# Row tiles in the first attention, and the shift rows held in the stacks of the second and third

## The chip, the cores and the metric

The kernel runs on one core of a Trainium2 chip. The metric is the device time of one execution in microseconds. Two runs of the kernel before gave 565.5 and 570.38 us, median 567.94.

## What is computed

Four blocks work one after the other on `x` of 4 x 256 x 128 (4 batches, 256 tokens, 128 features): a transformer block with modulation by a condition (layer 0), a graph attention over the first 20 tokens (layer 1), a block whose norm is scaled by the condition (layer 2), and a causal transformer block (layer 3). Layers 0, 2 and 3 each hold an attention with 16 heads; a head has 64 features in layer 0 and 8 in layers 2 and 3. Cut to that:

```python
def _attention(x, W_qkv, W_out, b_out):              # layer 0, HEADS, DH = 16, 64
    q, k, v = jnp.split(x @ W_qkv, 3, axis=-1)       # each (B, T, 16, 64)
    attn = jnp.einsum('bqhd,bkhd->bhqk', q, k) * DH ** (-0.5)
    attn = jax.nn.softmax(attn, axis=-1)
    out = jnp.einsum('bhqk,bkhd->bqhd', attn, v).reshape(B, T, 1024)
    return out @ W_out + b_out
# layer 2: the same with heads of 8, softmax divided by sqrt(128)
# layer 3: the same with heads of 8 and a causal mask
```

## The kernel before

Features lie on partitions, so `hT0` (layer 0) and `hL` (layers 2, 3) hold a normed batch as 128 features x 256 tokens. "Heavy" work is `gv` (the projections of layer 0) and the attentions, 12 of them in the order of layers, four batches each; "light" work is everything else: norms, output projections, MLPs, layer 1, the q, k, v of layers 2 and 3. `schedule()` (L153) lays both out in steps once, at build time; every engine walks that one list, TensorE through `walk` (L200). An attention takes two ticks a step (i = 0, 1, ...), one in the score half and one in the half of turned scores, values and shift rows.

One head goes through these operations:

- *Scores* (`scores`, L1288; the matmuls L1302, in layer 3 L1306 with a mask): q x k as 256 queries x 256 keys in one PSUM bank, 128 queries on partitions, in bf16. VectorE takes the negative maximum over keys (`negm`, L1019). For each group of 4 heads it splits the maxima into a high and a low bf16 part (`m2`).
- *Shift rows* (`shift_rows`, L1312; matmul L1317): `m2` of a group is transposed into a PSUM bank, ScalarE copies it to SBUF (`mT`, L843).
- *Turned scores* (`scores_t`, L1321): the same product with keys on partitions, each half of 128 keys one matmul (L1343) in f32 for layer 0, and one more (L1346) that adds the row of maxima: `sel` (one-hot rows) x `mT`. The bank is one of two; ScalarE takes the exponential from it (`pt`, L852).
- *Values* (`values`, L1349): layer 0 does two heads in one call (L1368), each in 64 columns of the array, and their sums (L1379) from `pairsum`, which POOL adds (L686). In layers 2 and 3 four heads share a call, and a column of ones in the padded values (`vpad`) gives the sums.

In layer 0, q and k are not formed. The setup multiplies for each head its 64-row Wq and Wk into a 128 x 128 matrix (`a0`, L524, ScalarE copies); `gv` (L1263) forms G = a0 x h, two heads at a time (L1268), then the values (L1277). G is kept in f32 (`gT` in `big`) and, by ScalarE, in bf16 (`gTb` in `room3`); scores are `gTb` x `hTb`, turned scores `hT0` x `gT`, over 128 rows.

In layers 2 and 3, q and k of a head have 8 rows and are split into three bf16 parts; a *stack* holds 9 x 8 = 72 rows of 128, so that one bf16 matmul gives the product of all parts. The parts go to a DRAM scratch (3 transfers), and 18 transfers (L667, SP's queue) bring them back as stacks into `big`. POOL zeroes the rest of the rows once per room (L697). `big` has two rooms, so two attentions can be under way.

The scores, the shift rows, G and V share two PSUM banks in an order fixed at build time (`s_plan`, L223): an entry takes the bank of the one two places before it and waits until that one's reader is done (`wait_s_bank_free`, L615):

```python
def attention(*a):                                   # in s_plan
    for i in range(STEPS):
        if i < H:
            plan.append(("s", U_BASE[a] + i))
        yield
        if mT_step(i) is not None:
            plan.append(("mT", G_BASE[a] + mT_step(i)))
        yield
S_BANK_OF = {key: n % 2 for n, key in enumerate(S_PLAN)}
```

TensorE's body of an attention (after L1398's `values`) is a loop over i: scores of head i, shift rows where `mT_step(i)` names a group (step 4(g+1)+1), turned scores of head i - 6, values from i - 8 on.

## Time and profile before

| | us | of the span |
|---|---|---|
| median of the runs shown (565.5, 570.38) | 567.94 | |
| profiled execution | 563.49 | |
| its span | 561.8 | 100% |
| TensorE matmuls (PE) | 477.4 | 85% |
| TensorE weight loads (PEld) | 333.3 | 59% |
| VectorE (DVE) | 321.5 | 57% |
| ScalarE (ACT) | 284.6 | 51% |
| GpSimd (POOL) | 125.7 | 22% |

The mean granted clock of TensorE is 0.967 of 2.4 GHz. Busy times are sums of durations in which a matmul's own drain is counted, so the distance from one start to the next tells what a matmul costs the engine, not its duration. An f32 matmul shows up as two records. In a timeline row "x4" means that four records in sequence are put together, and the brackets name the idle time ahead of it and what ended it.

### The profile page before, as it was taken

The page shows a single profiled execution, that of the slowest core. Times are in us where ns is not written, and L with a number is a line of the kernel's source. Part 1 is how long each engine was busy: PE and PEld are TensorE (multiplying, and loading weights), DVE is VectorE, ACT ScalarE, POOL GpSimd, SP SyncE. Part 2 cuts the span into 40 slices and gives each one's busy share as a digit, 9 for nine tenths or more (in the row PEclk, how much of TensorE's full clock was granted, in tenths as well). Part 3 has the DMA queues.
Part 4 walks back from the last instruction along what each step waited for, and adds up shares of the span by engine and source line. Part 5 has one row for each costly group of instructions (what it writes and reads, how often), then busy time and mean ns, then how long its engine had stood idle before and what let it go on. Part 6 is the DMA issues. An engine that isn't in the chain of part 4 may idle for free. (4 is left out here: it accounts for less than half of the span.)

```text
span 561.8 us, 9814 instructions
## 1 busy us (share of the span) xinstructions
PE 477.4 (85%) x3468; PEld 333.3 (59%) x3468; DVE 321.5 (57%) x908; ACT 284.6 (51%) x603; POOL 125.7 (22%) x174
## 2 busy tenths in 40 slices
PE   3777989999999999999978869846888969899965
PEld 2653555666676667776656537525555656767653
DVE  1178864345644448543466586637777766666521
ACT  1342345365453745447344845633666556766743
POOL 0451222222532317343380051101010101000000
PEclk9998899999999999999999989978999999999986
DMA  8823300000000000034003500446251616050000
GB/s 215 229 21 32 43 1 1 1 1 1 1 1 1 1 1 1 1 55 59 1 1 56 59 1 2 71 61 76 47 71 48 76 44 74 13 113 13 1 10 9
DMA packets 50623, 21.26 MB, mean 38 GB/s; under 512 B 22864, under 2 KB 49872, under 8 KB 50256
## 3 DMA queue, kind: packets, MB, share of 16 engines
q1 hardware_dynamic: 50576, 20.65, 21.8%
q8 instruction: 28, 0.46, 0.4%
q14 instruction: 19, 0.16, 0.1%
HBM read 16.97 MB, written 3.67 MB: 37 GB/s over the span
## 5 line engine op out<-in xcount | busy, mean ns | idle before, releaser
L852 ACT ACTIVATE pt<-psum 128x512 f32<-128x512 f32 (+1 forms) x192 | 107.4, 561 | 134.0 <-PE psum L1346 87.9
L1019 DVE TENSOR_REDUCE negm<-psum 128x2 f32<-128x512 f32 x128 | 87.3, 684 | 30.9 <-PE psum L1302 30.3
L1346 PE MATMUL psum<-mT,sel 128*128 128x256 bf16 (+1 forms) x384 | 94.7, 264 | 0.0
L686 POOL TENSOR_TENSOR pairsum<-pt 128x256 f32<-128x256 f32 x64 | 47.6, 744 | 163.9 <-ACT pt L852 163.8
L1343 PE MATMUL psum<-big,hT 128*128 128x256 f32 x256 | 75.3, 390 | 0.7 <-ACT mT L843 0.7
L750 POOL TENSOR_SCALAR xb<-xT,mods_all 128x256 f32<-128x256 f32 x24 | 22.1, 924 | 211.1 <-DVE xT L948 210.9
L1343 PE MATMUL psum<-big 128*128 128x256 bf16 (+1 forms) x256 | 62.8, 259 | 5.6 <-ACT mT L843 5.4
L1343 PEld LDWEIGHTS psum<-big,hT 128*128 128x128 f32 x256 | 39.7, 193 | 10.8 <-issue 1.4
L948 DVE SCALAR_TENSOR_TENSOR xT<-psum,mods_all,xb 128x256 f32<-128x256 f32 x20 | 9.7, 484 | 59.5 <-PE psum L1426 32.2
L1346 PEld LDWEIGHTS psum<-mT,sel 128*128 128x128 bf16 x384 | 37.6, 98 | 5.9 <-issue 0.2
L1302 PE MATMUL psum<-big 128*128 128x256 bf16 x128 | 25.5, 284 | 14.0 <-DVE negm L1019 8.8
L1268 PE MATMUL psum<-hT,pt 128*128 128x256 f32 x128 | 35.2, 406 | 1.2 <-ACT hT L814 0.7
L993 DVE COPY big<-psum 128x512 f32<-128x512 f32 x32 | 21.8, 684 | 24.6 <-PE psum L1268 23.7
L1368 PE MATMUL psum<-pt,room 128*64 128x256 f32 x256 | 34.9, 393 | 0.0
L1047 DVE TENSOR_TENSOR oT<-psum,rden 128x256 f32<-128x256 f32 x64 | 26.7, 417 | 14.0 <-ACT rden L868 14.0
L1368 PE MATMUL psum<-pt,vpad 128*32 128x256 f32 (+1 forms) x512 | 32.6, 374 | 1.5 <-DVE oT L1047 1.5
L1343 PEld LDWEIGHTS psum<-big 128*128 128x128 bf16 x256 | 25.1, 98 | 11.7 <-issue 8.7
L1014 DVE TENSOR_REDUCE negm<-psum 128x1 f32<-128x128 f32 x64 | 18.3, 286 | 22.3 <-PE psum L1308 22.1
L1268 PEld LDWEIGHTS psum<-hT,pt 128*128 128x128 f32 x128 | 23.5, 198 | 9.7 <-issue 3.2
L1306 PE MATMUL psum<-big 128*128 128x128 bf16 (+1 forms) x128 | 24.9, 248 | 4.6 <-DMA big<-scratch 1.9
L1302 PE MATMUL psum<-hTb,room 128*128 128x256 bf16 x128 | 24.9, 276 | 4.0 <-DVE big L993 1.5
L1345 PE MATMUL psum<-mask_kq,identb 128*128 128x128 bf16 x128 | 28.0, 219 | 0.0
(181 smaller groups left out, 925.8 us busy)
## 6 DMA issues: line engine op xcount, KB each, us to landing
big<-scratch SPq DMA_DIRECT2D x144, 64.0 KB
scratch<-room SPq DMA_DIRECT2D x24, 128.0 KB, 1.8
adj_s<-adj SPq DMA_DIRECT2D x16, 110.0 KB, 3.8
w0s<-w SPq DMA_DIRECT2D x1, 1536.0 KB, 11.5
w3s<-w SPq DMA_DIRECT2D x1, 1088.0 KB, 13.1
room<-wqk SPq DMA_DIRECT2D x1, 1024.0 KB, 10.3
xT<-x_t SPq DMA_DIRECT2D x4, 128.0 KB, 9.5
w1s<-w SPq DMA_DIRECT2D x1, 512.0 KB, 11.1
```

Of the source, the lines that this page charges most:

```text
L686: nc.gpsimd.tensor_tensor(pairsum[:, u % SUM_RING, :], pt[:, pt_slot(u), 0:T], pt[:, pt_slot(u), T:2 * T], ALU.add).then_inc(pairsum_ready, 1)
L750: nc.gpsimd.tensor_scalar(xb[:, b], xT[:, b], mod(gb, b), None, ALU.add).then_inc(xb_ready, 1)
L852: nc.scalar.activation(pt[:, pt_slot(u), 0:width], psum[:, ST_BANK + u % 2, 0:width], ACT.Exp, scale=EXP_SCALE[layer]).then_inc(pt_ready, 1)
L1019: ins = nc.vector.tensor_reduce(negm[:, g, :, j], bk.rearrange("p (q k) -> p q k", q=NT), AX_X, ALU.max, negate=True)
L1047: nc.vector.tensor_tensor(oT[:, b % ROOMS, c, :], psum[:, O_BANK + o % 2, 0:T], rden[:, o % 2, :], ALU.mult).then_inc(o_done, 1)
L1268: ins = nc.tensor.matmul(s_bank("G", n, b)[:, (h % 2) * T:(h % 2 + 1) * T], a0[:, h, :], hT0[:, b % H_ROOMS], start=True, stop=True)
L1302: ins = nc.tensor.matmul(bk[:, q * T:(q + 1) * T], lhs, keys, start=True, stop=True)
L1306: nc.tensor.matmul(bk[:, at:at + (q + 1) * 128], lhs, keys[:, 0:(q + 1) * 128], start=True, stop=False)
L1343: nc.tensor.matmul(dst, lhs, rhs[:, q0:T], start=True, stop=False)
L1345: nc.tensor.matmul(bk[:, at:at + 128], identb[:], mask_kq[:], start=False, stop=False)
L1346: ins = nc.tensor.matmul(dst, sel[:, j, :], shift[:, q0:T], start=False, stop=True)
L1368: ins = nc.tensor.matmul(bk[at:at + m, qk:T], lhs, pt[:, pt_slot(u_base + h), k * T:(k + 1) * T - qk], start=(k == 0), stop=(k == NT - 1))
```

## The change

In layer 0 q and k are formed now, 64 rows a head, the two heads of a pair in rows 0 to 63 and 64 to 127 (`qk0` in f32 and `qk0b` in bf16, in the places of `gT` and `gTb`). `score_pair` and `turned_pair` issue both heads of a pair in one step, each as a matmul over 64 rows, into two banks; they take both banks of their kind at once. The scores of heads i, i+1 come at every even i. A turned pair waits (`pt_ready`) for the exponentials of the whole pair before; a turned head waited for that of the head two before it. The product of the weights in the setup goes; in its place the first `gv` transposes the 16 blocks of `wqk` (128 columns each) in four parts, copied by ScalarE and VectorE in turn, and the 64-row weights arrive by two transfers onto 128 partitions. The copy `hTb` of the normed batch goes.

In layers 2 and 3 the maxima become rows 96 to 127 of the stacks: ScalarE writes the shift rows of a group into the query side of its four heads (32 partitions x 1024 elements instead of 128 x 256), POOL writes the one-hot rows into the key side once per room (4 copies), and the products with `sel` go. Scores read the first 72 rows alone.

The shift rows of a group come one step earlier in all attentions. A norm of layer 0 may begin once the projections of the batch three before are done. The second light tick of a step is given only to a phase begun earlier, and where the light work is walked first, only its first tick is now.

The diff, cut to what the text speaks of:

```diff
-    return GH * (group + 1) + 1
+    return GH * (group + 1)
...
+def score_heads(layer, i):
+
+    if layer != 0:
+        return [i] if i < H else []
+    return [i, i + 1] if i < H and i % 2 == 0 else []
+
+
+def turned_heads(layer, i):
+
+    n = i - ST_LAG
+    if layer != 0:
+        return [n] if 0 <= n < H else []
+    return [n, n + 1] if 0 <= n < H and n % 2 == 0 else []
...
-        gT = big[:, :, :].rearrange("p r (h t) -> p r h t", h=H)
+        qk0 = big[:, :, :].rearrange("p r (c s t) -> p r c s t", c=H // 2, s=2)
...
-                for n in range(4):
-                    act.wait_ge(a0_full, n + 1)
-                    nc.scalar.copy(a0[:, 4 * n:4 * n + 4, :], psum[:, n % 2, :]).then_inc(a0_free, 1)
...
-                pe.wait_ge(wqk_in, 16)
-                for n in range(4):
-                    if n >= 2:
-                        pe.wait_ge(a0_free, n - 1)
-                    for h in range(4 * n, 4 * n + 4):
-                        mm = nc.tensor.matmul(psum[:, n % 2, D * (h % 4):D * (h % 4) + D], wqk0s[:, 0, h, :],
-                                              wqk0s[:, 1, h, :], start=True, stop=True)
-                    mm.then_inc(a0_full, 1)
...
+                                by_half = sel[SHIFT_ROW:128].unsqueeze(2).broadcast_to([128 - SHIFT_ROW, GH, NT, 128])
+                                for g in range(GROUPS):
+                                    keys = stacks[SHIFT_ROW:128, b % ROOMS, 1, GH * g:GH * (g + 1), :]
+                                    nc.gpsimd.tensor_copy(keys.rearrange("p h (n t) -> p h n t", n=NT), by_half
+                                                          ).then_inc(stack_zero, 1)
...
-                            nc.scalar.copy(mT[:, at % 2, :], s_bank("mT", at)[:, 0:T // 2].bitcast(BF16)
-                                           ).then_inc(mT_ready, 1)
+                            rows = s_bank("mT", at)[:, 0:T // 2].bitcast(BF16)
+                            if layer == 0:
+                                nc.scalar.copy(mT[:, at % 2, :], rows).then_inc(mT_ready, 1)
+                            else:
+
+                                nc.scalar.copy(stacks[SHIFT_ROW:128, b % ROOMS, 0, GH * g:GH * (g + 1), :],
+                                               rows[SHIFT_ROW:128].unsqueeze(1).broadcast_to([128 - SHIFT_ROW, GH, T])
+                                               ).then_inc(mT_ready, 1)
                         if 0 <= i - ST_LAG < H:
...
-                        if i < H:
-                            u = U_BASE[layer, b] + i
-                            at = G_BASE[layer, b] + i // GH
-                            g, j = at % 2, i % GH
+                        for h in score_heads(layer, i):
+                            u = U_BASE[layer, b] + h
+                            at = G_BASE[layer, b] + h // GH
+                            g, j = at % 2, h % GH
...
+                    if b == 0:
+                        pe.wait_ge(wqk_in, 16 * 2)
+                        for n in range(W_PARTS):
+                            wait_s_bank_free(pe, "W", n)
+                            for j in range(4):
+                                ins = nc.tensor.transpose(s_bank("W", n)[:, j * 128:(j + 1) * 128],
+                                                          wqk0s[:, 4 * n + j, :], ident[:])
+                            ins.then_inc(w_full, 1)
+                        pe.wait_ge(w_by_act, W_PARTS // 2)
+                        pe.wait_ge(w_by_dve, W_PARTS // 2)
                     pe.wait_ge(h_ready, h_after("0a", b))
                     for n in range(H // 2):
                         wait_s_bank_free(pe, "G", n, b)
-                        for h in (2 * n, 2 * n + 1):
-                            ins = nc.tensor.matmul(s_bank("G", n, b)[:, (h % 2) * T:(h % 2 + 1) * T], a0[:, h, :],
-                                                   hT0[:, b % H_ROOMS], start=True, stop=True)
+                        for s in range(2):
+                            ins = nc.tensor.matmul(s_bank("G", n, b)[:, s * T:(s + 1) * T],
+                                                   wqk0t[:, s, 128 * n:128 * (n + 1)], hT0[:, b % H_ROOMS],
+                                                   start=True, stop=True)
                         ins.then_inc(g_full, 1)
                         yield
                     pe.wait_ge(weights_in, 16 * 6)
...
-                        keys = hTb[:, b % H_ROOMS] if layer == 0 else stacks[:, b % ROOMS, 1, h]
-                        qs = gTb[:, b % ROOMS, h] if layer == 0 else stacks[:, b % ROOMS, 0, h]
-                        if layer == 0:
-                            pe.wait_ge(hb_ready, b + 1)
-                            pe.wait_ge(gb_ready, H // 2 * b + h // 2 + 1)
+                        keys, qs = stacks[0:STACK_ROWS, b % ROOMS, 1, h], stacks[0:STACK_ROWS, b % ROOMS, 0, h]
...
+                    def score_pair(pair):
+
+                        pe.wait_ge(gb_ready, H // 2 * b + pair[0] // 2 + 1)
+                        for h in pair:
+                            wait_s_bank_free(pe, "s", u_base + h)
+                        for q in range(NT):
+                            for h in pair:
+                                half = slice(DH0 * (h % 2), DH0 * (h % 2 + 1))
+                                ins = nc.tensor.matmul(s_bank("s", u_base + h)[:, q * T:(q + 1) * T],
+                                                       qk0b[half, b % ROOMS, h // 2, 0, q * 128:(q + 1) * 128],
+                                                       qk0b[half, b % ROOMS, h // 2, 1, :], start=True, stop=True)
+                                if q == NT - 1:
+                                    ins.then_inc(s_full, 1)
 
...
+                        pe.wait_ge(pt_ready, u - 1)
+                        if j == 0:
+                            pe.wait_ge(mT_ready, g + 1)
+                        for k in range(NT):
+                            lhs, rhs = stacks[:, b % ROOMS, 1, h, k * 128:(k + 1) * 128], stacks[:, b % ROOMS, 0, h]
+                            q0 = k * 128 if layer == 3 else 0
+                            at = k * T
+                            dst = bk[:, at:at + T - q0]
+                            ins = nc.tensor.matmul(dst, lhs, rhs[:, q0:T], start=True, stop=(layer == 2))
+                            if layer == 3:
+                                ins = nc.tensor.matmul(bk[:, at:at + 128], identb[:], mask_kq[:], start=False, stop=True)
+                        ins.then_inc(st_full, 1)
+
+                    def turned_pair(pair):
+
+                        u = u_base + pair[0]
+                        g = g_base + pair[0] // GH
                         if u >= 2:
-                            pe.wait_ge(pt_ready, u - 1)
-                        if layer == 0:
-                            pe.wait_ge(g_ready, H // 2 * b + h // 2 + 1)
-                        if j == 0:
+                            pe.wait_ge(pt_ready, u)
+                        pe.wait_ge(g_ready, H // 2 * b + pair[0] // 2 + 1)
+                        if pair[0] % GH == 0:
                             pe.wait_ge(mT_ready, g + 1)
                         if u == 0:
                             pe.wait_ge(more_consts, 1)
-                        shift = mT[:, g % 2, :]
                         for k in range(NT):
-                            if layer == 0:
-                                lhs, rhs = hT0[:, b % H_ROOMS, k * 128:(k + 1) * 128], gT[:, b % ROOMS, h]
-                            else:
-                                lhs, rhs = stacks[:, b % ROOMS, 1, h, k * 128:(k + 1) * 128], stacks[:, b % ROOMS, 0, h]
-                            q0 = k * 128 if layer == 3 else 0
-                            at = k * T
-                            dst = bk[:, at:at + T - q0]
-                            nc.tensor.matmul(dst, lhs, rhs[:, q0:T], start=True, stop=False)
-                            if layer == 3:
-                                nc.tensor.matmul(bk[:, at:at + 128], identb[:], mask_kq[:], start=False, stop=False)
-                            ins = nc.tensor.matmul(dst, sel[:, j, :], shift[:, q0:T], start=False, stop=True)
-                        ins.then_inc(st_full, 1)
+                            for h in pair:
+                                half = slice(DH0 * (h % 2), DH0 * (h % 2 + 1))
+                                nc.tensor.matmul(psum[:, ST_BANK + h % 2, k * T:(k + 1) * T],
+                                                 qk0[half, b % ROOMS, h // 2, 1, k * 128:(k + 1) * 128],
+                                                 qk0[half, b % ROOMS, h // 2, 0, :], start=True, stop=False)
+                            for h in pair:
+                                half = slice(DH0 * (h % 2), DH0 * (h % 2 + 1))
+                                ins = nc.tensor.matmul(psum[:, ST_BANK + h % 2, k * T:(k + 1) * T],
+                                                       sel[half, h % GH, :], mT[half, g % 2, :], start=False, stop=True)
+                                if k == NT - 1:
+                                    ins.then_inc(st_full, 1)
```

TensorE in the first attention, one pair of heads, in the kernel before: scores (L1302), turned halves (L1343, L1346), values (L1368) and sums (L1379).

```order
L1302 MATMUL psum<-hTb,room 128x256 x2
L1343 MATMUL psum<-big,hT 128x256
L1346 MATMUL psum<-mT,sel 128x256
L1343 MATMUL psum<-big,hT 128x256
L1346 MATMUL psum<-mT,sel 128x256
L1302 MATMUL psum<-hTb,room 128x256 x2
L1343 MATMUL psum<-big,hT 128x256
L1346 MATMUL psum<-mT,sel 128x256
L1343 MATMUL psum<-big,hT 128x256
L1346 MATMUL psum<-mT,sel 128x256
L1368 MATMUL psum<-pt,room 64x256 x4
L1379 MATMUL psum<-pairsum,ones 64x256 x2
```

The same place now: scores of a pair (L1370), its turned scores (L1417, L1422), values (L1446) and sums (L1457).

```order
L1370 MATMUL psum<-room 128x256 x4
L1417 MATMUL psum<-big 128x256 x2
L1422 MATMUL psum<-mT,sel 128x256 x2
L1417 MATMUL psum<-big 128x256 x2
L1422 MATMUL psum<-mT,sel 128x256 x2
L1446 MATMUL psum<-pt,room 64x256 x4
L1457 MATMUL psum<-pairsum,ones 64x256 x2
```

The instructions are as many as before; the four scores of a pair now stand together, and of the turned scores the same half of both heads stands side by side.

TensorE in the first attention, a projection of the next batch (L1268) with what follows it, in the kernel before, with the semaphores that are waited for.

```order
L1268 MATMUL psum<-hT,pt 128x256 [waits max_done]
L1268 MATMUL psum<-hT,pt 128x256
L1302 MATMUL psum<-hTb,room 128x256 [waits gb_ready,hb_ready,g_ready]
L1302 MATMUL psum<-hTb,room 128x256
```

And now: a projection (L1321) with the scores of a pair behind it (L1370), and in the same step the shift rows (L1381), with two products of layer 1 (L1561, L1567) between.

```order
L1321 MATMUL psum<-hT,pt 128x256 [waits max_done]
L1321 MATMUL psum<-hT,pt 128x256
L1370 MATMUL psum<-room 128x256 [waits g_ready,gb_ready]
L1370 MATMUL psum<-room 128x256 x3
L1561 MATMUL psum<-sfT,w1s 128x256 [waits nz_ready,sf_ready]
L1561 MATMUL psum<-sfT,w1s 128x256
L1567 MATMUL psum<-sfT,w1s 128x20 [waits sf_ready]
L1567 MATMUL psum<-sfT,w1s 128x20
L1381 MATMUL psum<-identb,m 128x128 [waits m2_ready,max_done]
L1381 MATMUL psum<-identb,m 128x128
```

The pair's scores wait for the copy (`g_ready`) of the projection right ahead of them, and the shift rows for the maximum (`max_done`) of scores that went out a few instructions earlier.

TensorE in the second attention, in the kernel before: scores (L1302), turned halves (L1343) each with its shift product (L1346), and two transposes of a norm (L1259).

```order
L1302 MATMUL psum<-big 128x256 x2
L1259 MATMUL psum<-ident,xn 128x128 x2
L1343 MATMUL psum<-big 128x256
L1346 MATMUL psum<-mT,sel 128x256
L1343 MATMUL psum<-big 128x256
L1346 MATMUL psum<-mT,sel 128x256
L1302 MATMUL psum<-big 128x256 x2
```

And now: scores (L1352), shift rows (L1381), turned halves (L1398), and two transposes of a norm (L1293).

```order
L1293 MATMUL psum<-ident,xT 128x128 x2
L1352 MATMUL psum<-big 128x256 x2
L1381 MATMUL psum<-identb,m 128x128 x2
L1398 MATMUL psum<-big 128x256 x2
L1352 MATMUL psum<-big 128x256 x2
```

The products with `sel` are gone here, and the shift rows stand between a head's scores and the turned scores that need them.

## Rows read from the trace of the kernel before

**Rows 1.** table of windows: window, length, busy time, clock, DMA share, GB/s
```profile
core 0: us, PE busy (x) PEld busy (x) DVE busy (x) ACT busy (x) POOL busy (x), PEclk, DMA share, GB/s
50.00:277.00 227.00, 217.25 (x1292) 148.02 (x1291) 124.06 (x286) 111.22 (x232) 72.30 (x95) 0.99 0.09 13
277.00:374.00 97.00, 75.30 (x569) 53.29 (x567) 60.99 (x165) 51.05 (x110) 28.26 (x36) 0.96 0.24 35
374.00:507.40 133.40, 111.42 (x1111) 78.48 (x1112) 93.27 (x310) 78.47 (x177) 8.23 (x9) 0.96 0.40 61
507.40:561.80 54.40, 41.11 (x370) 30.44 (x366) 21.30 (x78) 29.84 (x61) 1.85 (x2) 0.87 0.02 8
```

**Rows 2.** timeline, TensorE, one head and a pair: start, duration, engine, line, operation
```profile
151.22 0.38 PE L1302 MATMUL psum<-hTb,room 128*128 128x256 bf16 x2
151.44 0.60 PE L1343 MATMUL psum<-big,hT 128*128 128x256 f32 x2
151.87 0.27 PE L1346 MATMUL psum<-mT,sel 128*128 128x256 bf16 x1
151.98 0.60 PE L1343 MATMUL psum<-big,hT 128*128 128x256 f32 x2
152.41 0.27 PE L1346 MATMUL psum<-mT,sel 128*128 128x256 bf16 x1
152.62 1.08 PE L1368 MATMUL psum<-pt,room 128*64 128x256 f32 x8
153.53 0.60 PE L1379 MATMUL psum<-pairsum,ones 128*64 128x256 f32 x4
154.06 1.12 PE L1277 MATMUL psum<-w0s,hT 128*128 128x512 f32 x2
```

**Rows 3.** groups of instructions by line and form
```profile
L852 ACT ACTIVATE pt<-psum 128x512 f32<-128x512 f32 x128 | 76.2, 596 | 106.2 <-PE psum L1346 60.4 <-PE psum L1379 45.2
...
L843 ACT COPY mT<-psum 128x256 bf16<-128x256 bf16 x48 | 17.3, 360 | 7.5 <-PE psum L1317 7.5
L914 ACT COPY wT<-psum 128x512 f32<-128x512 f32 x16 | 9.4, 585 | 7.9 <-PE psum L1524 7.7
...
L686 POOL TENSOR_TENSOR pairsum<-pt 128x256 f32<-128x256 f32 x64 | 47.6, 744 | 163.9 <-ACT pt L852 163.8
```

**Rows 4.** timeline, TensorE and VectorE, two uses of the banks
```profile
138.89 1.03 PE L1268 MATMUL psum<-hT,pt 128*128 128x256 f32 x4
139.75 0.38 PE L1302 MATMUL psum<-hTb,room 128*128 128x256 bf16 x2
140.45 0.68 DVE L993 COPY big<-psum 128x512 f32<-128x512 f32 x1
141.18 0.28 PE L1317 MATMUL psum<-identb,m 128*128 128x128 bf16 x2 [1.05 <-DVE big L993]
...
171.72 0.38 PE L1302 MATMUL psum<-hTb,room 128*128 128x256 bf16 x2
172.15 0.69 DVE L1019 TENSOR_REDUCE negm<-psum 128x2 f32<-128x512 f32 x1 [0.50 <-PE psum L1302]
```

**Rows 5.** timeline, TensorE and SP's queue, first scores of attentions and stack transfers
```profile
374.19 0.61 PE L1302 MATMUL psum<-big 128*128 128x256 bf16 x2 [5.02 <-DMA big<-scratch]
...
434.03 10.30 SPq L667 DMA_DIRECT2D big<-scratch  x18
...
451.76 0.23 PE L1306 MATMUL psum<-big 128*128 128x128 bf16 x1 [1.73 <-DMA big<-scratch]
```

**Rows 6.** timeline of the start, VectorE and TensorE
```profile
9.62 0.15 DVE L508 TENSOR_TENSOR bout<-vec 128x1 f32<-128x1 f32 x1
...
12.52 7.19 PE L524 MATMUL psum<-room 64*128 64x128 f32 x32 [4.18 <-DMA room<-wqk]
...
20.64 0.66 PE L1250 MATMUL psum<-ident,xT 128*128 128x128 f32 x2 [0.93 <-PEq L433]
```

91 lines of the change are left out of this document (61 added, 30 removed).

## The prediction

> **What bounds the kernel now.** I read the table of windows first, cut at the places where the stages change. In the stretch from 50 to 277 us, which is nearly all of the first attention, TensorE is busy 217.25 of 227 us, while VectorE has 124 and ScalarE 111 [rows 1]: there the end moves one for one with TensorE's work, as long as nobody else is late. In the later stretches it is busy 75 of 97, 111 of 133 and 41 of 54 us: it waits for others there, and less work for it need not show. The timeline of one head in the first stretch gives the prices [rows 2]. Scores: 151.22 to 151.44, 0.22 us for two matmuls. Scores the other way round: each half is an f32 product of 0.43 us (two records; 151.44 to 151.87) and a shift product of 0.11 (151.87 to 151.98), so 1.08 for both halves. Then a pair of heads has its values in 0.91 and its sums in 0.53 us, in column tiles: eight records of 256 f32 columns in 0.91 us, where four records in the full array take 0.86 (138.89 to 139.75 [rows 4]). So two column tiles do run at the same time.
>
> The waits come third. Scores, shift rows, projections and values of the first attention share two PSUM banks in a fixed order, and each takes the bank of the entry two before it. At 141.18 the shift rows stood 1.05 us for such a bank, because a projection 1.4 us before them had not been copied out [rows 4]. Last, the second and third attention: their first scores start when the stacks have come through DRAM. At 374.19 TensorE had waited 5.02 us for that, at 451.76 another 1.73; the latter's 18 transfers were issued from 434.03 on [rows 5], 17.7 us earlier, of which no engine's work is a part.
>
> **The change, part by part.** All sums are made against the profiled execution, 563.49 us (span 561.8). The median of the two runs shown is 567.94, 0.8% above it.
>
> 1. Row tiles. 64 heads cost 0.22 + 1.08 = 1.30 us each, 83.2 us. If the two heads of a pair, one in rows 0 to 63 and one in rows 64 to 127, run at once, half goes: -41.6 us. The trace shows no two row tiles side by side (the only 64-row matmuls, in the setup, all use the same half), so this is bounded: by 0 if the halves take turns, by 41.6 since two can't do better than half. The nearest row is the column tiles, which overlap almost fully [rows 2], and the pair writes two different banks as they write two column ranges; I take the whole 41.6. The page "TensorE: Matmul & The Clock Gate" of the Trainium skill, Part 3, reports 3.07 times for four row tiles where four would be ideal; at that efficiency, an estimate, two tiles would save 29 us instead of 42 and the sum below would end some 12 us higher.
>
> 2. Changes of tile mode. Going into the column tiles costs 0.21 instead of 0.11 us (152.41 to 152.62), and out of them 0.53 instead of 0.44 (153.53 to 154.06): some 0.095 each way [rows 2]. Counted in the order of TensorE's instructions, the first attention has 63 such changes now and 151 afterwards, as light work in the full array comes between row tiles: 88 x 0.095 = +8.4 us. For row tiles themselves no row shows it: 0 to twice that.
>
> 3. New waits for the two banks. A pair takes both at once. (a) The shift rows now stand in the same step as the scores and need the bank of the pair's first head, which VectorE has yet to reduce. Scores issued at 171.72 are reduced from 172.15 for 0.69 us [rows 4], so the bank is free 1.12 us after their start, 0.90 after their issue. This happens with nothing between in 5 of 16 groups, and with two small transposes (0.22) between in 4: 5 x 0.9 + 4 x 0.7 = 7.3. (b) A pair behind a projection needs the bank of that projection; before, a single head took the older one. Copying out took until 141.13 for one issued by 139.75 [rows 4], 1.4 us with a queue on VectorE and about 0.95 without one. 9 places: 8.5. Together +15.8, less what the drains of point 2 share with them: +15. Behind the waiting instruction on TensorE stand the turned products, so ScalarE's exponentials are late by as much. Bounds: 0, if light work covers it, to 25.
>
> 4. ScalarE and the norm chains. A turned pair waits for both exponentials of the pair before (0.596 us each [rows 3]) with a rescaling between them in ScalarE's order, some 2.4 us in all, where single heads had a bank to spare; between two turned pairs TensorE has values, sums and scores, 0.91 + 0.53 + 0.22 us plus changes of mode. Short pairs without light work wait about 0.5 us: 2 or 3 per batch. A norm's two transposes come about 1 us closer to each other. I take +4 us (0 to 10).
>
> 5. Start. The product of the 64-row weights goes: the matmuls ran from 12.52 for 7.19 us after a wait of 4.18 for their data, and the next stage began at 20.64; without them it can begin after VectorE's last constant at 9.62 [rows 6]. In their place come 16 transposes of the same columns at 0.225 us each (7.19/32), 3.6 us, and a last copy, about 1 us. That is -10.8 + 4.6 = -6; four pair waits of point 3 stand in the first projections, so I take -5 (-8 to -2).
>
> 6. Second and third attention. The shift products go: 128 of 0.11 and in the third 64 of 0.11 and 64 of half that, 24.6 us of TensorE. Against it stands ScalarE's copy of the shift rows: 256 elements take 0.36 us, 512 of another copy 0.585 [rows 3]; now there are 1024, about 1.03 by the same slope, +0.67 x 32 = 21.5 us. Its cover is ScalarE's idle time, 55 of 133 us [rows 1], and the copy is asked for a step earlier. From each start of scores to the issue of the next stacks only some 5 of 16 heads lie on the path; the rest is the 17.7 us of transfers [rows 5], which stays. Six such periods at about 0.5 to 0.9 us, and the tail at up to 2.6, less the longer copies ahead of the q and k parts: I take -5 (-12 to +9). POOL's eight copies of the one-hot rows (an estimate by 0.744 for 256 elements [rows 3]: up to 3 us each) lie ahead of the stacks' transfers, while these wait for q and k; POOL is busy 28 of 97 us there [rows 1]. Taken as nothing; uncovered, 12 us per room.
>
> Sum: -41.6 + 8.4 + 15 + 4 - 5 - 5 = -24. That gives 539 on the profiled execution's scale and 541 on one between it and the median.
>
> **The rivals.**
> - *The waits don't come.* Light work and the other attention's steps cover points 3 and 4, and half of point 6 shows: -41.6 + 8.4 - 5 - 12 = -50, 513, or 517 on the median's scale. For it: the light steps stand between many pairs. Against: 9 pairs directly behind a projection.
> - *All of it comes back as waits in the first attention.* TensorE gives up what it wins to VectorE and ScalarE: only points 5 and 6 remain, 553.5, or 557. For it: both banks are taken at once everywhere. Against: those engines are busy half the time [rows 1].
> - *The longer copies are on the path.* ScalarE issues them ahead of the q and k parts, and the 21.5 us come back in full where the stacks gate the start: 563.5 - 19 + 21.5 = 566, or 570, no change. Against: the step of lead.
> - *The halves take turns.* Row tiles don't overlap, so point 1 is 0 while the waits and mode changes stay: 539 + 41.6 = 581, or 585, slower by 3%. Place: every turned pair; it decides once less than about 40% of the overlap is reached. For it: no row tile pair was ever seen in this trace. Against: the column tiles' 0.91 us.
>
> **How the numbers follow.** The forecast 0.52, no waits 0.16, all given back 0.16, copies on the path 0.07, taking turns 0.09. From 515 to 560 it holds the first three; the two left out have 0.16. A measurement of this kernel tells about 2% from no change, here 556.6 and 579.3. Faster by more than that are the first two and half of the third, whose 557 lies at that edge: 0.76. Slower is the last without its lower edge: 0.07. The rest, 0.17, is within 2%.
>
> **What would show it.** Point 1: in the new profile a turned pair from its first f32 product to the values behind it in 1.1 to 1.3 us, matmuls of the two halves starting some ns apart; 2.2 us would mean turns. Point 3: waits of the shift rows on the maximum and of the pair's scores on a projection's copy, about 0.9 us each, 15 us in total; fewer than 5 would make it the first rival. Point 4: turned products waiting for exponentials, about 4 us. Point 5: the second stage beginning near 10 us and the first exponential some 5 us earlier. Point 6: first scores of the second and third attention still released by transfers, 27 us apart in the third, with the shift copy at about 1.03 us. The prediction is wrong if the first attention gets shorter by less than 8 us or by more than 30.

## The result, and the profile after

The changed kernel takes 575.37 us by the median of 11 runs, the kernel before 568.18 by that of 10: ratio 1.0133, 95% interval 1.0093 to 1.0174. It is slower by 1.3%, clear of the noise, though inside the 2% that the prediction took for no change; 541 was forecast. Runs of one kernel differ by some per cent: medians here take all of them, ratios leave out those over 1.5% above the fastest run of the same kernel, and the profiled executions of e1, e4, e5 and f4 below are such longer ones. The changed kernel's profiled execution took 573.1 us (span 571.1, mean clock 0.919, before 0.967), 9.6 us more than that of before.

The exponentials cut both executions into the same stages (first and last start of L852 before, of L884 after):

| stage | before | after | forecast |
|---|---|---|---|
| to the first exponential | 50.8 | 43.7 (-7.1) | -5 |
| first attention, first to last exponential | 233.7 | 227.7 (-6.0) | -14.2 |
| from there to the end: rest of layer 1, layers 2 and 3 | 277.3 | 299.7 (+22.4) | -5 |

The windows of the changed kernel: the four of [rows 1] (the last one to the new end), then the two stages of the table.

```profile
50.00:277.00 227.00, 196.48 (x1330) 123.13 (x1327) 124.60 (x294) 113.87 (x238) 86.33 (x114) 0.99 0.08 11
277.00:374.00 97.00, 73.65 (x474) 46.98 (x473) 57.83 (x158) 52.52 (x101) 19.81 (x24) 0.83 0.23 39
374.00:507.40 133.40, 103.45 (x893) 66.93 (x892) 85.60 (x287) 82.56 (x162) 8.21 (x9) 0.88 0.37 52
507.40:571.10 63.70, 45.82 (x364) 32.35 (x364) 24.11 (x88) 38.17 (x73) 1.84 (x2) 0.84 0.07 16
43.70:271.40 227.70, 193.71 (x1312) 119.79 (x1312) 128.15 (x298) 112.58 (x235) 82.42 (x109) 0.99 0.10 12
271.40:571.10 299.70, 227.55 (x1754) 150.66 (x1754) 170.22 (x540) 175.98 (x341) 35.17 (x42) 0.85 0.26 40
```

The same two stages of the kernel before:

```profile
50.80:284.50 233.70, 222.35 (x1321) 151.00 (x1318) 129.53 (x299) 113.83 (x239) 79.54 (x105) 0.99 0.09 12
284.50:561.80 277.30, 221.94 (x2010) 158.59 (x2010) 169.56 (x540) 156.76 (x341) 31.09 (x38) 0.94 0.28 43
```

In the first attention TensorE is busy 28.6 us less and idle 22.6 us more (34.0 against 11.4). In the last stage it has 256 matmuls less and is yet busy 5.6 us *more*: the granted clock fell from 0.94 to 0.85. From the matmuls' own records, with the time of each that starts in a stretch at 1.2 GHz halved, the work at 2.4 GHz is 189.5 us after and 211.1 before (-21.6; 24.6 was forecast), and the stretches at 1.2 GHz cost 37.6 us against 10.4 (+27.2). TensorE's idle time there grew from 55.4 to 72.2 (+16.8). The three make the +22.4. That is an account of where the time is, and not yet of what caused it.

What TensorE waits for in the last stage (us in all, times, longest): the output projections (L1510, whose wait has no releaser in the profile), turned scores on the exponentials, and the norms. First the changed kernel, then the kernel before, where the same three cost 13.1 us instead of 32.4:

```profile
PE psum L1510 <- issue: 11.1, 7, 2.1
PE psum L1398 <- ACT pt L884: 10.7, 19, 1.4
PE psum L1302 <- DVE xn L1003: 10.6, 14, 2.2
```

```profile
PE psum L1426 <- issue: 6.7, 7, 2.1
PE psum L1259 <- DVE xn L971: 6.2, 10, 2.2
PE psum L1343 <- ACT pt L852: 0.2, 1, 0.2
```

One pair of heads in the first attention, to set beside [rows 2]:

```profile
172.21 0.39 PE L1370 MATMUL psum<-room 64*128 64x256 bf16 x4
173.61 0.41 PE L1302 MATMUL psum<-ident,xn 128*128 128x128 f32 x2 [1.00 <-DVE xn L1003]
174.45 0.29 PE L1381 MATMUL psum<-identb,m 128*128 128x128 bf16 x2 [0.43 <-DVE negm L1055]
174.66 0.70 PE L1417 MATMUL psum<-big 64*128 64x256 f32 x4
175.20 0.28 PE L1422 MATMUL psum<-mT,sel 64*128 64x256 bf16 x2
175.31 0.60 PE L1417 MATMUL psum<-big 64*128 64x256 f32 x4
175.74 0.28 PE L1422 MATMUL psum<-mT,sel 64*128 64x256 bf16 x2
175.95 1.99 PE L1523 MATMUL psum<-hL,w0s 128*128 128x256 f32 x8
```

The turned scores of both heads go from 174.66 to 175.95, 1.29 us with the changes of mode at both ends; two heads took 2.16. So the halves do run together. What TensorE waits for in that stage (us in all, times, longest):

```profile
PE psum L1381 <- DVE negm L1055: 10.4, 9, 3.4
PE psum L1370 <- DVE big L1029: 4.4, 5, 0.9
PE psum L1417 <- ACT pt L884: 3.1, 6, 0.6
PE psum L1302 <- DVE xn L1003: 3.0, 3, 1.0
PE psum L1370 <- DVE room L1038: 2.8, 3, 0.9
```

The start, beside [rows 6]: the transposes of the weights (L1312) take 3.89 us in place of 7.19, and the first projection (L1321) comes at 18.22.

```profile
13.50 3.89 PE L1312 MATMUL psum<-ident,room 128*128 128x128 f32 x16
18.22 1.10 PE L1321 MATMUL psum<-hT,pt 128*128 128x256 f32 x4 [0.83 <-DVE pt L1022]
```

ScalarE's groups of the shift copy and of layer 3's exponentials, beside [rows 3]:

```profile
L874 ACT COPY big<-psum 32x1024 bf16<-32x1024 bf16 x32 | 32.1, 1004 | 25.7 <-PE psum L1381 25.4
L884 ACT ACTIVATE pt<-psum 128x384 f32<-128x384 f32 x64 | 30.2, 483 | 18.1 <-PE psum L1400 17.7
```

The copy takes 1.00 us, near the 1.03 estimated. One of the 32, on ScalarE's timeline:

```profile
437.68 1.00 ACT L874 COPY big<-psum 32x1024 bf16<-32x1024 bf16 x1 [2.24 <-PE psum L1381]
438.71 0.49 ACT L884 ACTIVATE pt<-psum 128x384 f32<-128x384 f32 x1
439.10 0.41 ACT L898 ACTIVATE rden<-rden 128x256 f32<-128x256 f32 x1
439.54 0.51 ACT L900 ACTIVATE rden<-rden,lnd 128x256 f32<-128x256 f32 x1
439.95 0.47 ACT L884 ACTIVATE pt<-psum 128x384 f32<-128x384 f32 x1
```

the product of VectorE that needs the rescaling:

```profile
440.07 0.42 DVE L1090 TENSOR_TENSOR oT<-psum,rden 128x256 f32<-128x256 f32 x1 [0.81 <-ACT rden L900]
```

and what TensorE does meanwhile, as a timeline row and as two windows:

```profile
440.60 3.34 PE L1510 MATMUL psum<-oT,wp2s 128*128 128x256 f32 x8 [1.40 <-issue]
```

```profile
437.70:440.60 2.90, 1.32 (x16) 0.89 (x15) 1.90 (x8) 2.66 (x5) 0.00 (x0) 1.00 0.64 71
440.60:444.10 3.50, 3.50 (x11) 2.57 (x12) 0.55 (x3) 0.00 (x0) 0.00 (x0) 0.56 0.63 69
```

ScalarE works without a break from the copy to the last exponential, 2.66 of 2.90 us, and the rescaling (L898, L900) stands behind the copy in its order. VectorE's product waits for it, and the output projection (L1510), which reads that product, starts at 440.60, 0.11 us after it ends. TensorE is busy 1.32 of the 2.90 us at 2.4 GHz; then it is granted 1.2 GHz, and the projection takes 3.34 us. The same projection of the kernel before took 1.97, after a wait of 0.54.

### The profile page after: what moved, and what is told of

It is laid out like the page before. It is cut to its first block and busy times, and to the rows that moved or that the text cites. A ratio compares the mean times of both kernels' runs of the same rounds, so it can differ in the third digit from the quotient of the medians.

```text
span 571.1 us, 9221 instructions
## 1 busy us (share of the span) xinstructions
PE 447.0 (78%) x3196; PEld 288.2 (50%) x3196; DVE 322.6 (56%) x910; ACT 300.9 (53%) x597; POOL 135.2 (24%) x186
## 3 DMA queue, kind: packets, MB, share of 16 engines
q1 hardware_dynamic: 50656, 20.65, 21.6%
## 5 line engine op out<-in xcount | busy, mean ns | idle before, releaser
L884 ACT ACTIVATE pt<-psum 128x512 f32<-128x512 f32 (+1 forms) x192 | 104.9, 556 | 92.5 <-PE psum L1422 40.4
L1398 PE MATMUL psum<-big 128*128 128x256 bf16 (+1 forms) x256 | 52.5, 276 | 11.0 <-ACT pt L884 10.7
L874 ACT COPY big<-psum 32x1024 bf16<-32x1024 bf16 x32 | 32.1, 1004 | 25.7 <-PE psum L1381 25.4
L1417 PE MATMUL psum<-big 64*128 64x256 f32 x256 | 40.5, 408 | 3.1 <-ACT pt L884 3.1
L1446 PE MATMUL psum<-pt,vpad 128*32 128x256 f32 (+1 forms) x512 | 37.8, 421 | 1.4 <-DVE oT L1090 1.4
L1398 PEld LDWEIGHTS psum<-big 128*128 128x128 bf16 x256 | 24.6, 104 | 22.6 <-ACT pt L884 17.0
L1352 PE MATMUL psum<-big 72*128 72x256 bf16 x128 | 28.1, 307 | 9.2 <-DVE negm L1055 4.6
L1446 PE MATMUL psum<-pt,room 128*64 128x256 f32 x256 | 35.0, 394 | 0.0
L1321 PE MATMUL psum<-hT,pt 128*128 128x256 f32 x128 | 33.6, 394 | 1.6 <-DVE pt L1022 0.8
L1029 DVE COPY big<-psum 128x512 f32<-128x512 f32 x32 | 21.7, 685 | 16.8 <-PE psum L1321 16.5
L1356 PE MATMUL psum<-big 72*128 72x128 bf16 (+1 forms) x128 | 25.8, 253 | 5.6 <-DVE negm L1052 3.9
L851 ACT CAST room<-big 128x512 bf16<-128x512 f32 x32 | 19.3, 611 | 16.7 <-DVE big L1029 16.6
L1321 PEld LDWEIGHTS psum<-hT,pt 128*128 128x128 f32 x128 | 22.5, 189 | 10.3 <-issue 5.2
L1052 DVE TENSOR_REDUCE negm<-psum 128x1 f32<-128x256 f32 x64 | 26.6, 415 | 0.0
L1417 PEld LDWEIGHTS psum<-big 64*128 64x128 f32 x256 | 19.9, 190 | 12.4 <-ACT pt L884 4.9
L1358 PE MATMUL psum<-mask_qk,identb 128*128 128x128 bf16 x128 | 25.3, 222 | 0.0
## 6 DMA issues: line engine op xcount, KB each, us to landing
w1s<-w SPq DMA_DIRECT2D x1, 512.0 KB, 10.4
```

Source lines behind the costliest of these rows:

```text
L874: nc.scalar.copy(stacks[SHIFT_ROW:128, b % ROOMS, 0, GH * g:GH * (g + 1), :], rows[SHIFT_ROW:128].unsqueeze(1).broadcast_to([128 - SHIFT_R ...
L884: nc.scalar.activation(pt[:, pt_slot(u), 0:width], psum[:, ST_BANK + u % 2, 0:width], ACT.Exp, scale=EXP_SCALE[layer]).then_inc(pt_ready, 1)
L1052: ins = nc.vector.tensor_reduce(negm[:, g, 1, j:j + 1], bk[:, 128:384], AX_X, ALU.max, negate=True)
L1321: ins = nc.tensor.matmul(s_bank("G", n, b)[:, s * T:(s + 1) * T], wqk0t[:, s, 128 * n:128 * (n + 1)], hT0[:, b % H_ROOMS], start=True, sto ...
L1352: ins = nc.tensor.matmul(bk[:, q * T:(q + 1) * T], lhs, keys, start=True, stop=True)
L1356: nc.tensor.matmul(bk[:, at:at + (q + 1) * 128], lhs, keys[:, 0:(q + 1) * 128], start=True, stop=False)
```

## The experiments

Twelve kernels ran, four at a time on one chip. The runs of the kernel before on these chips had medians of 576.5, 571.3 and 574.0 us, so a kernel is judged by its ratio to before on its own chip (e1 to e4, e5 to e8 and f1 to f4 share one each) and by stages. "Last stage" is the third row of the table above, in the kernel's profiled execution; "for stacks" is the part of it that TensorE waited for the transfers of stacks (6.9 us before, 2.5 after); the changed kernel on another chip (e8) waited 8.1. The kernel before was profiled on none of these three chips, and each stage is from one execution.

| run | median of all runs, us | ratio [95%] | first attention | last stage | PE busy, clock | for stacks |
|---|---|---|---|---|---|---|
| e1_dummy | 579.3 | 1.0172 [0.978, 1.056] | 231.2 | 302.9 | 232.9, 0.90 | 16.8 |
| e2_first_only | 561.0 | 0.9931 [0.985, 1.001] | 228.7 | 284.4 | 224.3, 0.92 | 19.1 |
| e3_second_only | 590.7 | 1.0442 [1.024, 1.065] | 233.6 | 304.5 | 224.9, 0.85 | 13.9 |
| e4_neither | 564.9 | - | 227.2 | 291.8 | 208.3, 0.90 | 29.0 |
| e5_rows_late | 558.1 | 0.9705 [0.962, 0.979] | 224.6 | 289.2 | 226.2, 0.93 | 16.7 |
| e6_late_23 | 585.5 | 1.0223 [1.014, 1.030] | 230.5 | 306.9 | 228.5, 0.84 | 7.2 |
| e7_pool_spread | 565.9 | 0.9831 [0.976, 0.990] | 231.7 | 285.7 | 213.5, 0.89 | 18.8 |
| e8_changed_again | 583.1 | 1.0076 [0.998, 1.017] | 231.6 | 298.5 | 221.5, 0.87 | 8.1 |
| f1_spread_late0 | 557.2 | 0.9764 [0.968, 0.985] | 228.7 | 282.5 | 214.2, 0.88 | 14.8 |
| f2_spread_dummy | 562.5 | 0.9852 [0.975, 0.995] | 228.7 | 292.3 | 228.4, 0.91 | 22.0 |
| f3_rows_late_again | 561.2 | 0.9840 [0.974, 0.995] | 224.6 | 292.4 | 228.3, 0.93 | 16.6 |
| f4_no_overlap | 571.0 | 0.9896 [0.974, 1.006] | 235.2 | 292.8 | 228.2, 0.92 | 16.7 |

### First four: which half of the change, and what in it

The first theory was the clock alone. e1 puts a product of the removed size back:

```diff
                             dst = bk[:, at:at + T - q0]
+                            nc.tensor.matmul(dst, sel[:, j, :], rhs[:, q0:T], start=True, stop=True)
                             ins = nc.tensor.matmul(dst, lhs, rhs[:, q0:T], start=True, stop=(layer == 2))
```

> The changed kernel, and ahead of each turned half of layers 2 and 3 a product of the size of the shift product that was removed (sel x the query stack, overwritten by the real product right behind it, read by nobody): TensorE has the 24.6 us of work back, ScalarE keeps its copy of 1024 elements. Theory 'clock' (with that work gone TensorE stands longer between, and the clock it is granted in layers 2 and 3 falls from 0.96 to 0.86, which costs more than the work did): the granted clock from the last exponential of layer 0 on returns above 0.93, layers 2 and 3 with the end take 278 to 288 us instead of 299.7, the kernel 555 to 565 us. Rival 'copy' (the copy of 1.0 us on ScalarE is what is late): the time stays at 575 or rises, up to 590, since the copy is untouched and work is added. Rival 'row tiles' (layer 0 now ends in another phase, and layers 2 and 3 start worse for that): 575 to 585.

The clock came back from 0.85 to 0.90 only, and with a last stage of 302.9 us and a median of 579.3 nothing was won. By the records 21 us of work came back and the stretches at 1.2 GHz cost 16 us less. The stage is far from the 278 to 288 us of "clock", but the interval of the ratio is too wide for this run to decide alone; "copy" and "row tiles" are left standing.

e2 keeps the row tiles and undoes the rest in layers 2 and 3:

```diff
-                            if layer == 0:
-                                nc.scalar.copy(mT[:, at % 2, :], rows).then_inc(mT_ready, 1)
-                            else:
...
+                            nc.scalar.copy(mT[:, at % 2, :], rows).then_inc(mT_ready, 1)
...
-                            ins = nc.tensor.matmul(dst, lhs, rhs[:, q0:T], start=True, stop=(layer == 2))
+                            nc.tensor.matmul(dst, lhs, rhs[:, q0:T], start=True, stop=False)
...
+                            ins = nc.tensor.matmul(dst, sel3[:, j, :], mT[:, g % 2, q0:T], start=False, stop=True)
```

> Row tiles alone: layer 0 as changed, layers 2 and 3 with their shift products and the short copy (256 elements) again, as before; the shift rows stay one step earlier everywhere. Theory 'clock': 550 to 560 us, granted clock in layers 2 and 3 back above 0.93. Rival 'copy': the same time, 550 to 560; it differs from 'clock' only in the run with the dummy products. Rival 'row tiles': 570 or more, layers 2 and 3 with the end at 290 us or more.

561.0 us beside e1's 579.3 on the same chip (nine of e2's ten runs are below e1's fastest, 571.1), and 18.5 us less in the last stage with the same number of matmuls. "Row tiles" falls, and so does the clock alone, by which e1 and e2 should lie some 5 us apart. What differs is the copy (1.00 against 0.37 us), the rows of the scores and the one-hot copies. The changed order of the light work is in e2 as well; no run takes it alone.

e3 is the kernel before with layers 2 and 3 as changed (`layer != 0` branches of the diff, the earlier step there alone).

> Layers 2 and 3 as changed (shift rows in the stacks, one step earlier there, scores over 72 rows, one-hot copies by POOL), layer 0 and its setup as before. Theory 'clock' and rival 'copy': 580 to 592 us, slower than before by what layers 2 and 3 lost in the changed kernel (22 us) or nearly; granted clock in layers 2 and 3 below 0.90 for 'clock', anything for 'copy'. Rival 'row tiles': 560 to 570.

590.7 us, 1.044 of before, the clock of its last stage 0.85. Its fastest run (586.9) is above the slowest of the 19 of before (585.7). So the loss is the second half's own and owes nothing to the row tiles or the order of the light work, which are as before here.

e4 is e2 without the shift products; it leaves out the subtraction of the maxima in layers 2 and 3, so its output differs and it has no ratio:

```diff
-                            ins = nc.tensor.matmul(dst, sel3[:, j, :], mT[:, g % 2, q0:T], start=False, stop=True)
-EXP_SCALE = {0: float(DH0) ** -0.5, 2: 1.0, 3: float(DH) ** -0.5}
+EXP_SCALE = {0: float(DH0) ** -0.5, 2: 1e-6, 3: 1e-6}
```

> Row tiles, and in layers 2 and 3 neither shift products nor the long copy: ScalarE makes the short copy (256 elements), nobody reads it; the maxima are not subtracted there and the exponentials have a small scale instead. It leaves out the shift of these two softmaxes. Theory 'clock': TensorE lacks the work as in the changed kernel, the granted clock in layers 2 and 3 stays below 0.90 and the time between 565 and 575 us. Rival 'copy': with the copy short and the work gone, layers 2 and 3 take 270 us or less, the kernel 548 or less.

The runs don't decide: nine of ten took 556.5 to 569.9 us, with a median of 564.9 at the edge of what "clock" gave, and one 547.5, inside the 548 of "copy". In the profiled execution (565.7 us), with the copy short as in e2, TensorE was busy 16 us less (224.3 to 208.3), but the stage was 7.4 us longer: TensorE waited 29.0 us for stacks instead of 19.1, and the clock went from 0.92 to 0.90. That the missing work earns little is suggested by this, not shown; f1 and f2 ask again.

### Second four: the copy and the earlier step

In e2 ScalarE stood 26.4 us ahead of its 32 short copies, waiting for shift rows; before, it stood 0. So the earlier step was suspected too. e5 and e6 move it back, e7 takes the long copy from ScalarE.

```diff
-    return GH * (group + 1)
+    return GH * (group + 1) + (0 if layer in () else 1)
```

> Row tiles, layers 2 and 3 as before (shift products, short copy), and the shift rows back at step 4(g+1)+1 in all layers. Against the run with row tiles alone it changes only the step of the shift rows. There ScalarE stood 26.4 us ahead of its 32 copies in layers 2 and 3, waiting for shift rows that TensorE had not been able to make; in the kernel before, at the later step, it stood 0. Theory 'early' (asked for a step earlier, the shift rows stop TensorE for the maxima and ScalarE for TensorE, with exponentials queued behind): ScalarE's wait ahead of the copies in layers 2 and 3 below 8 us, TensorE's wait for the bank of the shift rows in layer 0 near 0, the ratio to before 0.965 to 0.98. Rival (the wait costs nothing, the exponentials were not due yet): 0.985 to 0.995, as with row tiles alone.

Half of it came, at a ratio inside what "early" gave. ScalarE's wait in layers 2 and 3 is gone, and the first attention is 4.1 us shorter than in e2 (224.6 here and in f3, 228.7 and 227.2 in e2 and e4; the changed kernel's own went from 227.7 to 231.6 between two chips); TensorE's wait for the shift rows went from 10.5 to 2.3 us, but scores now wait 6.8 us for `mT`'s copy. The last stage was not shorter than e2's (289.2 against 284.4, on another chip), so its part in layers 2 and 3 is not shown.

e6 does it in layers 2 and 3 of the changed kernel: `(0 if layer in (0,) else 1)`.

> The changed kernel, with the shift rows of layers 2 and 3 back at the step 4(g+1)+1; layer 0 untouched. Theory 'early': 6 to 12 us less than the changed kernel, ratio to before 0.99 to 1.005. Theory 'copy' (the 1.0 us copy itself is what is late): the copy now stands right ahead of the exponentials that need it, so the time is that of the changed kernel or up to 8 us more, 1.01 to 1.03.

A ratio of 1.0223 beside e8's 1.0076, with intervals that overlap, and the last stage 8.4 us longer: the gain that "early" asked for is absent, and the result is what "copy" gave. ScalarE no longer waits ahead of its copy, and TensorE waits for the copy instead; first ScalarE's group, then TensorE's wait in the last stage:

```profile
L874 ACT COPY big<-psum 32x1024 bf16<-32x1024 bf16 x32 | 32.2, 1005 | 0.8
```

```profile
PE psum L1398 <- ACT big L874: 19.5, 22, 2.4
```

e7 lets GpSimd spread the rows:

```diff
+                            pool.wait_ge(mT_ready, at + 1)
+                            nc.gpsimd.tensor_copy(stacks[SHIFT_ROW:128, b % ROOMS, 0, GH * g:GH * (g + 1), :],
+                                                  mT[SHIFT_ROW:128, at % 2].unsqueeze(1).broadcast_to(
+                                                      [128 - SHIFT_ROW, GH, T])).then_inc(spread, 1)
...
-                                nc.scalar.copy(stacks[SHIFT_ROW:128, b % ROOMS, 0, GH * g:GH * (g + 1), :],
+                                nc.scalar.copy(mT[:, at % 2, :], rows).then_inc(mT_ready, 1)
```

> The changed kernel, but in layers 2 and 3 ScalarE copies only the 256 elements (0.36 us) and GpSimd, which is idle there, spreads them to the four heads in the stack (32x1024, 1.04 us by its one-hot copies). TensorE's work and the step of the shift rows are those of the changed kernel. Theory 'copy': 14 to 20 us less than the changed kernel, ratio to before 0.975 to 0.99. Theory 'early' or 'clock' alone: within 5 us of the changed kernel, 1.00 to 1.015.

> The changed kernel itself, on the chip of the three runs above, so that they are compared with it on one chip: 1.005 to 1.02 of before for every theory. Its stretch of layers 2 and 3 (from the last exponential of layer 0 to the end) near 300 us and its granted clock there near 0.86 for 'clock'.

e8, the changed kernel once more, has a ratio whose interval just holds 1, below the 1.0133 of its first measurement; its last stage is the same (298.5 us at 0.87, against 299.7 at 0.85). e7's ratio is 0.9831, e8's 1.0076 on the same chip, and the intervals don't meet: 2.45% of 571, about 14 us (4 by the nearest ends of the intervals), comes back when the long copy leaves ScalarE. The rows of the scores, the one-hot copies, the earlier step and TensorE's work are the same in both, so none of them makes this difference. The last stage, of e7 and then of e8:

```profile
275.50:561.20 285.70, 213.45 (x1754) 146.32 (x1754) 169.83 (x540) 154.69 (x341) 68.64 (x74) 0.89 0.29 42
```

```profile
278.10:576.60 298.50, 221.49 (x1754) 147.58 (x1754) 171.00 (x540) 176.12 (x341) 35.24 (x42) 0.87 0.26 40
```

ScalarE has 21.4 us less, the stage 12.8 less. TensorE runs the same matmuls in 8.0 us less, since the clock is higher, and is idle 4.8 us less. GpSimd takes the 33 us, in 1.04 us pieces. TensorE's waits for the exponentials fall from 10.3 us in e8 to 1.8, against 8.4 for GpSimd's copies, which are new, and 10.7 more for the stacks:

```profile
PE psum L1410 <- POOL big L713: 8.4, 14, 1.2
PE psum L1410 <- ACT pt L896: 1.8, 3, 1.4
```

### Last four: what the removed work is worth, and the row tiles

f1 is e7 with layer 0's shift rows at the later step; f2 adds e1's line; f3 is e5 again.

> The changed kernel with GpSimd spreading the shift rows to the stacks (ScalarE copies 256 elements), and the shift rows of layer 0 back at step 4(g+1)+1; layers 2 and 3 keep the earlier step and have no shift products. Theory 'copy': ratio to before 0.965 to 0.98, some 4 us better than the spread alone, from layer 0. If the removal of 24.6 us of shift products is worth anything once the copy is short, this is faster than row tiles with shift products (f3) by 8 us or more; theory 'clock' says it isn't (within 4 us of f3), since TensorE stands longer between and is granted a lower clock for what is left.

> The same with a product of the size of the shift product, read by nobody, ahead of each turned half of layers 2 and 3 (the 24.6 us of TensorE's work back), so that only that work differs from f1. Theory 'clock': the granted clock in layers 2 and 3 rises (in the kernel with the spread it was 0.88 there) to 0.93 or more, and the time stays within 5 us of f1, either way. Rival 'TensorE bounds': 12 to 24 us more than f1. Rival 'hidden' (the transfers and ScalarE set the pace, the clock doesn't matter): the same time, but the granted clock and the matmuls' time at 1.2 GHz unchanged.

> Row tiles, layers 2 and 3 as before and all shift rows at step 4(g+1)+1 (the kernel of e5), again, on the chip of the other three: 0.965 to 0.98 of before; granted clock in layers 2 and 3 above 0.90.

The last stage of f1 and of f2:

```profile
272.90:555.40 282.50, 214.20 (x1754) 145.80 (x1754) 169.61 (x540) 154.75 (x341) 68.64 (x74) 0.88 0.28 42
```

```profile
272.60:564.90 292.30, 228.41 (x2010) 165.61 (x2010) 169.86 (x540) 157.51 (x341) 68.62 (x74) 0.91 0.29 41
```

The products put back cost 5.3 us by the medians, 0.9% by the ratios, whose intervals overlap, and 9.8 in this stage, of which 7.2 are longer waits for stacks, which added work does not explain. By the records they are 22 us of work at 2.4 GHz, and the stretches at 1.2 GHz cost 19.0 us instead of 27.0. So "TensorE bounds", with 12 us or more, is not borne out, the clock gives 8 of the 22 back, and 0.93 was too much to expect (0.91). f1 beats f3 by 4.0 us in the medians, and their intervals overlap: once the copy is off ScalarE, removing the products is worth about 5 us, if anything. f3 itself, at 0.984, missed the 0.965 to 0.98 expected of it, where the same kernel had given 0.9705 as e5. f1, e5 and f3, the latter two one kernel, are all faster than both the kernel before and the changed one.

f4 issues the halves head by head:

```diff
-                        for k in range(NT):
-                            for h in pair:
+                        for h in pair:
+                            for k in range(NT):
```

> The kernel of f3, but in layer 0 the scores and turned scores of a pair are issued head by head, so that neighbours in TensorE's order use the same half of the rows and cannot run side by side. If the overlap of the row tiles carries layer 0, layer 0 gets longer by 25 to 38 us (37.5 us is what scores, turned scores and shift products lost in the trace of the changed kernel), the ratio to before 1.01 to 1.04. If layer 0 is set by waits for VectorE and ScalarE instead, they cover most of it: less than 15 us, ratio below 1.0.

The edit did not do all that its name says. One pair in f4:

```profile
172.53 0.40 PE L1360 MATMUL psum<-room 64*128 64x256 bf16 x4
173.18 0.44 PE L1283 MATMUL psum<-ident,xT 128*128 128x128 f32 x2 [0.25 <-DVE xT L970]
173.55 0.70 PE L1408 MATMUL psum<-big 64*128 64x256 f32 x2
174.08 0.27 PE L1412 MATMUL psum<-mT,sel 64*128 64x256 bf16 x1
174.09 0.70 PE L1408 MATMUL psum<-big 64*128 64x256 f32 x4
174.62 0.27 PE L1412 MATMUL psum<-mT,sel 64*128 64x256 bf16 x2
174.73 0.59 PE L1408 MATMUL psum<-big 64*128 64x256 f32 x2
175.17 0.27 PE L1412 MATMUL psum<-mT,sel 64*128 64x256 bf16 x1
175.37 0.65 PE L1436 MATMUL psum<-pt,room 128*64 128x256 f32 x4
```

The scores still run side by side, and the second head starts at 174.09, in the middle of the first: 1.82 us a pair, between 1.29 and 2.16. The first attention of f3 and of f4:

```profile
42.50:267.10 224.60, 194.02 (x1312) 121.47 (x1312) 126.92 (x298) 112.08 (x235) 78.75 (x105) 0.98 0.11 13
```

```profile
44.10:279.30 235.20, 212.37 (x1317) 133.75 (x1314) 126.58 (x298) 113.65 (x235) 78.41 (x105) 0.98 0.09 12
```

TensorE has 18.4 us more to do, and the stage is 10.6 longer in this execution (573.8 us; the four runs took 560.7 to 576.0): 0.58 of the work shows, and TensorE is idle 7.8 us less. That and the ratio below 1.0 are what the second reading, waits that cover most, had given. By the ratios f4 is 0.6% above f3 with intervals that overlap, so what the lost overlap costs in the kernel's time isn't settled. A full loss of the overlap wasn't tried.

## Why the prediction was wrong

It failed in point 6, the second and third attention: -5 was forecast and +22.4 came. Two sentences of it failed. "Its cover is ScalarE's idle time, 55 of 133 us": a mean over a stretch says nothing of what stands behind the copy in ScalarE's order, and exponentials, rescalings and norms do; TensorE waits for them. Taking the copy away (e7) gives about 14 us back, and asking for it later (e6) only moves the wait to TensorE. And "The shift products go ... 24.6 us of TensorE" was counted as work that can only help by going. It did go (21.6 us by the records), but TensorE was granted 1.2 GHz for 89 us of the stage instead of 31, which cost 27.2 us more. Idle time in sum doesn't settle the clock: TensorE is idle 72 us of this stage both in the changed kernel and in e7, at 0.85 and 0.89, and 84 us in e4, at 0.90. What is left of the +22.4 when the copy has moved, some 10 us, no run assigns: in e7 the clock still costs 27 us, and TensorE waits 18.8 us for the stacks. "Copies on the path" had the right mechanism, was given a chance of 0.07, and came out at 566 us on the profiled scale where 573.1 was measured: it had the copy's 21.5 us and no clock. The clock was in no rival, though [rows 1] show it at 0.96 and, in the stretch with the largest idle share (13.3 of 54.4 us), at 0.87.

That the transfers of stacks gate each attention's start did not hold either: TensorE waited for them 2.5 us in the last stage (6.9 before), and the first scores of the third attention came 30 to 32 us apart, where 27 was forecast, as what comes ahead of them had become later. With the copy off ScalarE the waits for stacks are back, 18.8 us in e7 and 14.8 in f1.

The one-hot copies, taken as nothing, had a small price: they take 1.0 us each, four of them stand in GpSimd's order ahead of a pair sum of the first attention, and TensorE waits 1.7 us for that sum. The kernels without these copies (e2, e4, e5, f3) show no such wait.

The rest held in kind, with sizes off:

- Point 1, -41.6: scores and turned scores with their products take 50.4 us instead of 88.9 (from one start to the next, without idle time), -38.5, with their own changes of mode in it. A turned pair's 1.29 us is half of 2.16 and 0.21 of mode changes. The Trainium skill ("TensorE: Matmul & The Clock Gate", Part 3) reports a speedup of 3.07 for four row tiles. The 29 us that the prediction estimated from it for two tiles lie below the 38.5 measured here.
- Point 2, +8.4: the other matmuls of the first attention take 9.9 us more. Points 1 and 2 together: 28.6 of the 33.2 us.
- Points 3 and 4, +19: TensorE is idle 22.6 us more. The shift rows behind a pair: 9 places as counted, 10.4 us where 7.3 was taken (the longest 3.4). Pairs behind a projection or its kind: 9 places, 8.8 us in all, 8.5 taken. Exponentials 3.1 and norms 3.0, where 4 was taken for both.
- Point 5, -5: the first exponential comes 7.1 us earlier.

By the prediction's own sign, a first attention shorter by less than 8 us, it was wrong there too: 6.0 us, where the points summed to 14.2. Points 1 and 2 gave 4.6 us less than their sum, and the waits took 3.6 more. The larger miss is point 6, whose bounds, -12 to +9, did not hold +22.4.

## What to carry to other kernels

In this kernel, work on an engine that waits for others was not free to keep, but not worth its length either (some 5 of 22 us): price a removal by what is late next, and count that the clock may fall. An instruction made longer is hidden only if nothing behind it in its engine's order is waited for; an average idle share is no cover, and a longer copy is better given to an engine whose queue is empty. Split a change of two halves: here the row tiles alone with the shift rows late (e5, f3) were 1.6 to 3% faster than before and the other half alone (e3) 4% slower.

## What the runs showed of the hardware

- The granted clock: 0.99 in the first attention, with TensorE busy 194 of 228 us, and 0.85 in the last stage, busy 228 of 300, where 89 us were at 1.2 GHz. Adding 22 us of unread products raised it from 0.88 to 0.91 (f1, f2). By the Trainium skill ("TensorE: Matmul & The Clock Gate", Part 1) the gate follows how busy the engine has lately been, and idleness brings half rate. The traces agree with that in kind, as in the two windows from 437.70 on (busy 1.32 of 2.90 us at full rate, then 0.56); the idle time of a whole stage doesn't give its clock, as the changed kernel and e7 show.
- Row halves start out of issue order: in f4 the second head's first product starts at 174.09, and the first head's second f32 product, issued ahead of it, at 174.19 (the row at 174.09 holds both; which is which is read from their durations, 0.48 us as a first product has, and 0.38).
- ScalarE's copy of 32 partitions x 1024 elements takes 1.00 us, that of 128 x 256 takes 0.37: four times the elements in a row and a quarter of the partitions cost 2.7 times as much.
